# Message layer of a graph network: projections placed amid the next block's sums, scalings between VectorE's chains

## The diff under test

The message layer leaves `pipeline` on TensorE and VectorE and gets an order of its own. On TensorE the projection of block b stands after the first 8, 8, 4, 3 or 6 tiles of the sums of block b+1 (b = 1 to 5), the turning of block b-1 after the rest of them, and the turnings of blocks 4 to 6 at the end. On VectorE the scaling of a block stands behind the chain of the block before it, except that those of block 2 and of the short block 6 stand inside the chains of blocks 1 and 5, ahead of the normalization. The statistics of block b-2 follow block b's chain, where it was those of block b-1.

```diff
+        PROJECT_AFTER = [None, 8, 8, 4] + [3] * (NBLK - 5) + [6]
...
-                        def project_and_turn(l, b, nt, p):
-                            project(l, b, nt, p)
-                            if KINDS[l] == "message":
+                        def message_blocks(l):
+                            tiles_of = lambda b: min(q, NT - b * q)
+                            bank = lambda b: (l + b) % 2
+                            sums(l, 1, q, bank(1), range(further, NT))
+                            project(l, 0, q, bank(0))
+                            for b in range(1, NBLK):
+                                sums(l, b + 1, tiles_of(b + 1), bank(b + 1), range(PROJECT_AFTER[b]))
+                                project(l, b, q, bank(b))
                                 if b == 1:
...
-                                if b:
+                                sums(l, b + 1, tiles_of(b + 1), bank(b + 1), range(PROJECT_AFTER[b], NT))
+                                if b < NBLK - 1:
                                     turn_out(b - 1, q)
-                                if b == NBLK:
-                                    turn_out(b, nt)
+                            project(l, NBLK, tiles_of(NBLK), bank(NBLK))
+                            for b in range(NBLK - 2, NBLK + 1):
+                                turn_out(b, tiles_of(b))
...
-                        def finish(l, b, nt, p):
+                        def finish(l, b, nt, p, inside=None):
...
                             statistics(lambda j: u[:, j, :], PER[kind]["std_ready"])
+                            if inside:
+                                inside()
                             normalize(lambda j: u[:, j, :]).then_inc(w_S("z_ready"), 1)
...
-                        def finish_and_count(l, b, nt, p):
-                            finish(l, b, nt, p)
-                            if KINDS[l] == "message":
+                        def message_blocks(l):
+                            tiles_of = lambda b: min(BLK // TILE, NT - b * (BLK // TILE))
+                            bank = lambda b: (l + b) % 2
+                            scale_block = lambda b: scale(l, b, tiles_of(b), bank(b))
+                            scale_block(0)
+                            scale_block(1)
+                            finish(l, 0, tiles_of(0), bank(0))
+                            finish(l, 1, tiles_of(1), bank(1), lambda: scale_block(2))
+                            for b in range(2, NBLK):
+                                finish(l, b, tiles_of(b), bank(b), (lambda: scale_block(NBLK)) if b == NBLK - 1 else None)
+                                if b + 1 < NBLK:
+                                    scale_block(b + 1)
                                 if b == 2:
                                     scale_operands(reach_steps)
-                                if b:
-                                    x2_statistics(b - 1, q)
-                                if b == NBLK:
-                                    x2_statistics(b, nt)
+                                x2_statistics(b - 2, tiles_of(b - 2))
+                            finish(l, NBLK, tiles_of(NBLK), bank(NBLK))
+                            for b in range(NBLK - 2, NBLK + 1):
+                                x2_statistics(b, tiles_of(b))
```

More of the change, by code:

```diff
@@ L866, in build @@
         x2_stats = sem("x2_stats")
+        PROJECT_AFTER = [None, 8, 8, 4] + [3] * (NBLK - 5) + [6]
+        assert len(PROJECT_AFTER) == NBLK
         def layers(ls):
@@ L1138, in _ @@
                                     last.then_inc(lists_turned, 1)
-                            pipeline(pe, l, lambda b, nt, p: sums(l, b, nt, p), lambda b, nt, p: project_and_turn(l, b, nt, p),
+                            if KINDS[l] == "message":
+                                first_sums_of(l)
+                                message_blocks(l)
+                                continue
+                            pipeline(pe, l, lambda b, nt, p: sums(l, b, nt, p), lambda b, nt, p: project(l, b, nt, p),
                                      (lambda: first_sums_of(l)) if l > ls[0] else None,
@@ L1332, in _ @@
                                 assert bias_st.n == BIAS_STEPS * (n + 1)
-                            pipeline(dve, l, lambda b, nt, p: scale(l, b, nt, p), lambda b, nt, p: finish_and_count(l, b, nt, p))
+                            if KINDS[l] == "message":
+                                message_blocks(l)
+                                continue
+                            pipeline(dve, l, lambda b, nt, p: scale(l, b, nt, p), lambda b, nt, p: finish(l, b, nt, p))
                     @block.sync
```

## What the kernel has to compute

```python
def _L1_gnn_ref(x, edge_index, edge_features, W, b):
    src, dst = (edge_index[0], edge_index[1])
    messages = x[src] @ W.T + b
    out = jax.ops.segment_sum(messages, dst, num_segments=n)
    counts = jnp.maximum(jax.ops.segment_sum(ones, dst, num_segments=n), 1.0)
    return jax.nn.relu(out / counts[:, None])
...
x = _layernorm(x + _L1_gnn_ref(x, edge_index, edge_weight, L1_gnn_W, L1_gnn_b), axis=-1)
x = _layernorm(x + _L2_gnn_ref(x, src, dst, ...), axis=-1)   # begins with a batch norm over all nodes
```

## Baseline

| what | value |
|---|---|
| measured time, median of 3 runs | 1287.67 us (1286.55 to 1288.09) |
| profiled execution | 1286.43 us, span 1284.1 us |
| TensorE matmuls busy | 987.3 us (77%) |
| VectorE busy | 875.0 us (68%) |
| ScalarE busy | 529.1 us (41%) |
| mean granted TensorE clock | 0.815 of full speed |
| message layer in the trace | about 533 to 612 us of the span |

### Profiler output for the unedited kernel

One profiled execution on the slowest core, in us unless ns is written; L12 is line 12 of the kernel. 1 busy time (PEld: TensorE's weight loads), 2 busy tenths in 40 slices (PEclk: granted clock), 3 DMA queues, 4 the chain that ended last, 5 costly groups with the idle time before them and its releaser, 6 DMA issues. The chain is left out here.

```text
span 1284.1 us, 18303 instructions
## 1 busy us (share of the span) xinstructions
PE 987.3 (77%) x6064; PEld 622.0 (48%) x6064; DVE 875.0 (68%) x2176; ACT 529.1 (41%) x1067; POOL 609.0 (47%) x770
## 2 busy tenths in 40 slices
PE   2289989999999999896746666666666666648997
PEld 1168855655655556353624444444444444325654
DVE  2879965764544466556557888888788888865443
ACT  1189932211111111111456656666666566633210
POOL 3100059959267230320167777777777777740000
PEclk9985579999999999898865567777776766758998
DMA  6100044000000000000453333333333333327111
GB/s 147 44 2 1 2 128 128 1 18 1 1 9 1 17 16 18 21 1 1 115 153 113 111 107 115 112 108 110 115 107 111 107 115 111 109 69 171 50 49 29
DMA packets 52558, 88.03 MB, mean 69 GB/s; under 512 B 12721, under 2 KB 38678, under 8 KB 52215
## 3 DMA queue, kind: packets, MB, share of 16 engines
q0 software_dynamic: 19888, 52.52, 14.0%
q1 hardware_dynamic: 30086, 32.72, 9.3%
q10 hardware_dynamic: 2492, 1.61, 0.5%
HBM read 71.05 MB, written 15.76 MB: 68 GB/s over the span
## 5 line engine op out<-in xcount | busy, mean ns | idle before, releaser
L1674 POOL DMA_INDIRECT counts_all<-kv_d,early_buf x391 | 377.2, 965 | 148.6 <-issue 146.3
L1062 PE MATMUL bank<-counts_all,parts 125*128 125x500 f16 (+2 forms) x1750 | 342.2, 355 | 6.6 <-PEq L602 3.5
L1062 PEld LDWEIGHTS bank<-counts_all,parts 125*128 125x128 f16 x1750 | 160.3, 98 | 175.4 <-issue 9.8
L1858 PE MATMUL bank<-counts_all 125*128 125x128 f16 x1218 | 128.8, 283 | 44.0 <-ACT counts_all L1960 43.6
L1858 PEld LDWEIGHTS bank<-counts_all 125*128 125x128 f16 x1218 | 106.8, 130 | 85.1 <-ACT counts_all L1960 82.7
L1873 PE MATMUL bank<-counts_all,parts 128*128 128x272 f16 x609 | 128.3, 366 | 5.4 <-DVE counts_all L1723 5.4
L1769 DVE TENSOR_TENSOR counts_all<-counts_all,bank 128x512 f32<-128x512 f32 x104 | 71.2, 685 | 80.2 <-DMA counts_all<-kv_d,early_buf 79.8
L1847 PE MATMUL bank<-rel_rows,ident_h 104*128 104x512 f16 x104 | 55.8, 536 | 83.7 <-ACT away L1950 60.7
L717 PE MATMUL bank<-parts 128*125 128x125 f16 x625 | 102.7, 324 | 11.8 <-DVE parts L636 11.8
L1950 ACT ACTIVATE away<-bank,lane_bias 125x512 f16<-125x512 f32 x170 | 109.0, 680 | 1.1 <-PE bank L1847 0.7
L1715 DVE TENSOR_TENSOR parts<-bank,early_buf 128x1012 f16<-128x1012 f32 (+1 forms) x104 | 105.6, 1016 | 0.0
(11 more groups left out here) (338 smaller groups left out, 1455.9 us busy)
## 6 DMA issues: line engine op xcount, KB each, us to landing
counts_d<-counts_all SPq DMA_DIRECT2D x1, 6835.9 KB
counts_all<-kv_d,early_buf POOLq DMA_INDIRECT x391
counts_all<-counts_d SPq DMA_DIRECT2D x1, 4785.2 KB
counts_all<-kv_d SPq DMA_DIRECT2D x25, 128.0 KB, 2.2
kv_d<-counts_all SPq DMA_DIRECT2D x6, 448.0 KB
counts_all<-counts_d SPq DMA_DIRECT2D x3, 683.6 KB
q_d<-counts_all SPq DMA_DIRECT2D x1, 1562.5 KB
x<-in_x SPq DMA_DIRECT2D x6, 250.0 KB
```

Of the source, the lines that this page charges most:

```text
L1062: last = T.matmul(agg_ps[p][:, 0:w], pin[:, s, part, :], counts[:, s, bass.ds(b * BLK, w)], start=(s + part == 0), stop=(s + part == NT))
L1674: G.indirect_dma_start(out=out_rows, out_offset=None, in_=table_d, in_offset=bass.IndirectOffsetOnAxis(ap=index, axis=0)).then_inc(signal, 16)
L1858: last = T.matmul(pick_ps[n % DEEP][:, k * C:(k + 1) * C], ohT[n % DEEP][:, tile - GTILES[n][0], k, :], Q[:, tile, part, :], start=(tile = ...
```

## Measured

Run time went down by 0.5%.

The changed kernel takes 1281.74 us (median of 21 runs, 1279.69 to 1288.69) against 1287.77 us of the kernel before (21 runs): ratio 0.995, 95% interval 0.9939 to 0.9962, so 6.03 us less. The profiled execution took 1279.85 us.

What follows compares the result with a forecast made beforehand. TensorE was taken as busy without a gap until about 593 us, then VectorE's three chains in a row as the tail. Estimated stages ended at about 606.6 against 612.1, so 5.5 us go: 1282.2 us, from 1279.8 to 1284.7.

Steps and rivals of the forecast that it cites:

- its chain runs under those sums and leaves the tail: Message layer, VectorE: block 4's earlier projection lets its chain run under block 5's sums; 5.5 us go, all on the path.
- The sum: Message layer's end: block 5's sums through the last three statistics end about 606.6 us, against near 612.1 before; 5.5 us less.
- since block 4's projection and a turning now lie ahead: TensorE: block 5's sums end near 590.7 us, with block 4's projection and a turning ahead of that end.
- The terms behind: VectorE after block 5's projection: its chain with short scaling 8.0 us, statistics 0.6, short chain 3.6, three statistics 1.5.
- The margin "about 1 us": Message layer: VectorE's scalings come about 1 us ahead of their projections on TensorE, so a stall was held unlikely.
- Block 4's projection was put near 581: TensorE: block 4's projection comes some 3 tiles (1.3 us) into block 5's sums, near 581 us instead of 589.2.
- The way to a slower time: TensorE: projections amid sums stall on VectorE's scalings and the clock falls, giving 1291.0 us; slower by over 0.2%: chance 0.03.
- The price put on it: Slower case, TensorE: four blocks of sums at 10.73/0.83 add 8.8 us, less 5.5 gained.

## Afterwards

### Why the prediction was right, and which of its terms were off

The forecast was 1282.2 us (1279.8 to 1284.7), faster; measured were 1281.74 us against 1287.77, ratio 0.995 (0.9939 to 0.9962).

- The main cause. Before, the projection of block 4 (of 0 to 6) came only after all of block 5's sums, so VectorE's chain for it started at 591.02 us, and three chains (of block 4, of block 5 and of the short block 6) stood in a row after block 5's sums. After, it starts at 581.08 and runs under those sums. The stretch of the message layer from the start of block 3's sums to the aggregation of the batch norm shrank from 57.62 to 51.34 us. With the changed kernel and only block 4's projection put back behind 24 of the 25 tiles, that stretch was 59.50 us and the time 1289.31 against 1286.98 us: the whole gain gone, for one number. With it after 12 tiles, not 3, the stretch was 53.51 us, 2.17 us over the changed kernel: block 4's chain started 3.8 us later, of which VectorE had 1.55 us idle ahead of block 5's scaling, and 2.2 us remain.

- The step "its chain runs under those sums and leaves the tail" was right, but it names block 4's early projection alone, where the runs show that at least three things are needed: that projection, VectorE's new order, and early projections of the blocks ahead. With TensorE's new order and VectorE's old one the stretch was 57.53 us, as before: block 4's chain stood behind block 5's scaling, which waited until all of block 5's sums were done. With VectorE's new order and the projections of blocks 1 to 5 late it was 59.44. With the projections of blocks 4 and 5 early but those of 1 to 3 late it was 60.74: TensorE stood still for 6.46 us within block 5's sums, as block 4's scaling came behind a chain of block 3 that had started late. So the early projections of blocks 1 to 3, all put back at once there, make room for block 4's. Block 5's early projection and the short scaling inside its chain were not taken out by themselves; what they add is not shown.

- The sum. Forecast were 5.5 us, measured 6.28 in the trace and 6.03 by the medians. The forecast took the end of the last statistics: in the trace it went from 612.13 to 605.96, where 606.6 was forecast. The mis-sized term is TensorE's: the end of block 5's sums was put at 590.7, "since block 4's projection and a turning now lie ahead", and they ended near 590.2. Only the projection is new there. Block 2's turning stood ahead of block 5's sums in both kernels (578.19 before, 578.29 after), and block 3's behind them in both (590.08 and 590.18). A turning moves the next sums by 0.44 us (590.08 to 590.52), which was counted without cause. The projection was counted at its busy 1.04 us, too, while the next sums start 0.87 us after it (580.00 to 580.87), since matmuls overlap. So block 5's chain started at 592.41, where its projection was to end at 592.8. The terms behind were nearly right: chain of block 5 with the short scaling inside it 7.94 us (8.0), statistics 0.60 (0.6), the short chain 3.48 (3.6), three statistics 1.53 (1.5).

- The margin "about 1 us" between a scaling and its projection was too wide. Block 4's projection was put near 581, though three tiles or 1.3 us behind the start of block 5's sums (578.63) is 579.9; it came at 580.00. Block 4's scaling ended at 579.23 and its projection started 0.77 us later; block 5's ended at 591.12 for a projection at 591.28, 0.16 us. No projection amid the sums stalled, but block 5's had little in hand.

- The way to a slower time, a stall amid the sums and then a lower clock, did not occur in the changed kernel, but it is real: it is what happened with the projections of blocks 1 to 3 put back behind 24 tiles, where the 22 tiles after the stall took 11.30 us in place of 9.47, and the projection 2.04 in place of 1.04. The stall of 6.46 us and these 2.83 are nearly all of the 9.40 us by which that stretch (60.74) exceeds the changed kernel's. The price put on it, four blocks at the granted clock of 0.83 that 540 to 550 us showed, took the mean of a mixed stretch for a level that lasts: in the kernel before, the granted clock was 0.57 from 540 to 544 us, behind waits of TensorE of 3.06 and 2.15 us, and 1.00 from 544 to 552.

### What to carry to other kernels

Where one engine's long stage hides a chain on another, look at when the chain of the last blocks can start: a projection kept behind the whole of the next block's sums leaves the chain's engine idle during them, and pays for it at the end, after the busy engine is done. To move a step forward takes room on both engines: a wait for data that comes late, left ahead of the moved work on the other engine, keeps the whole cost (here 57.53 us against 57.62). Here the pace had to be built up from the first blocks, or the moved step stalled the engine that had been busy without a gap (by 6.46 us).

### What the runs showed of the hardware

A wait of 5 to 7 us on TensorE cost more than itself: the projection after it took 1.98 to 2.04 us in place of 1.04, so it ran at half speed. In the changed kernel with the projections of blocks 1 to 3 put back behind 24 tiles, stretches around the stall of 6.46 us show the granted clock (the third number from the end) fall and rise again:

```profile
578.50:584.50 6.00, 0.00 (x0) 0.00 (x0) 4.68 (x17) 0.93 (x2) 0.00 (x0) 0.91 0.00 0
584.50:598.00 13.50, 13.25 (x57) 6.82 (x58) 6.53 (x24) 1.56 (x3) 0.00 (x0) 0.79 0.00 1
588.00:590.00 2.00, 2.00 (x7) 0.68 (x5) 1.32 (x2) 0.62 (x1) 0.00 (x0) 0.50 0.00 0
592.00:598.00 6.00, 6.00 (x33) 2.89 (x32) 1.93 (x7) 0.63 (x1) 0.00 (x0) 1.00 0.00 0
```

TensorE did nothing in the first stretch. The 0.79 of the second is a mean: the granted clock was 0.50, the lower of its two levels (1.2 and 2.4 GHz), from 584 to 590 us, and 1.00 from 592. In the same sums of the changed kernel (580 to 590 us) the granted clock was 1.00. Where block 4's projection stood after 12 tiles of block 5's sums, a wait of 1.99 us left block 5's projection at 1.11 us. A wait of about 3 us went either way. At the start of the message layer, ahead of the same 12 matmuls, TensorE was idle for 3.06 us with TensorE's new order alone, and they took 2.71 us at a granted clock of 1.00; with the projections of blocks 1 to 3 put back it was idle for 3.04 us, and they took 5.18 us at 0.50. In both, TensorE had been busy at 1.00 until the wait; why they differ is open. The Trainium skill, page "TensorE: Matmul & The Clock Gate", Part 1, says that a gate passes half of the clock's pulses while the array has had little to do, and all of them once it is busy; the trace agrees, with 2.04 us against 1.04 for the same eight matmuls.
